# Scores of each group's first pair, second query block, as three products of rounded parts made by GpSimd

## The chip, the cores and the metric

One core of a Trainium2 chip. The metric is the device time of one execution in microseconds, the median of three runs.

## The reference

One transformer-like layer over 16 batches of 256 tokens with 128 features. What matters here is the attention:

```
xn = layernorm(x)
qkv = einsum('bse,ehd->bshd', xn, qkv_w) + qkv_b        # 16 heads, D = 64
logits = einsum('bqhd,bkhd->bhqk', q, k) / sqrt(64)
logits = where(tril, logits, very negative)
attn = einsum('bhqk,bkhd->bqhd', softmax(logits), v)
x + einsum('bqhd,hde->bqe', attn, out_w) + out_b + channel_mix(xn)
```

`channel_mix` is a small gated network on the same xn: sigmoid(xr W_r) * (relu(xk W_k)^2 W_v), with xr and xk mixed from a token and the one before it.

## The kernel before

The work goes in steps: one batch has STEPS = 4 of them (t = 0 to 3), and each step handles a group of 4 heads, that is 2 pairs of heads. q and k of a pair lie in one tile, one head in partitions 0 to 63 and the other in 64 to 127 (`HALVES`). Query block 0 (128 rows) sees 128 keys, query block 1 sees 256; a head's scores are thus 128 x 384 (`CAUSAL`), block 0 in columns 0 to 127 and block 1 in 128 to 383.

Every engine runs its own hand-written order of work for a step (`step_work`), and semaphores tie them. For step s:

- TensorE: the scores of both pairs of the step (`score_pair`, L482 to L494), two side jobs (projections to q, k, v, or parts of the channel mix, `side_work`, L428 to L480, by the table `JOBS`), the output projection of step s-3 (`out_work`), a third side job, the transposes of the probabilities of step s-1 (`turn_head`, L496), a fourth side job, the products with v of step s-2 (`pv_work`, L551).
- VectorE (L842): xnT_lo for t = 3 (L819), then for each head the masked scaled scores with their row maxima (`top_head`, L734, instruction L741), reciprocals of the row sums (L751), the in-place normalization of heads 0 and 2 (L758), copies of transposed probabilities (L767), the low part of the attention output (L770), and work for the channel mix and the layer norm.
- ScalarE (L682): exponentials (L664), evictions of the side jobs (q and k at L640), copies.
- GpSimd (L356): normalization of head 3 of step s-1, a few things that depend on t (t = 1: variance and inverse root, L360 and L363; t = 2: k_act and its high part, L366 and L368; t = 3: x_step, L372), normalization of head 1 of step s (L352, two instructions of 128 and 256 columns), then for t = 0 the parts of x_mix (L378 and L381), for t = 2 the low part of k_act (L386). Weights are split once, in the first steps.
- SyncE issues loads and the store.

The scores are f32 products; each f32 matmul shows as two MATMUL instructions in the trace. Most other projections are already three products of rounded parts: high x high, high x low, low x high (`split_product`, L421). The high part is a value rounded to float32r, the low part the difference from it. In the loop over batches 1 to 14 every engine runs the four steps as a body; batches 0 and 15 are written out.

The order of TensorE at the start of a step, cut:

```
for j in range(PAIRS_PER): score_pair(s, j)
side_work(s, 0); side_work(s, 1); out_work(s)
side_work(s, 2)
for k in range(GROUP): turn_head(s, k)
side_work(s, 3); pv_work(s)
```

Of the kernel before, what the change touches and what calls it, by code (L numbers as in the profile page):

```python
# [5 lines left out]
ALU = mybir.AluOpType  # L6
# [4 lines left out]
P = 128  # L11
# [53 lines left out]
class Step:  # L65
# [31 lines left out]
    def groups(self):  # L97
        return self.count(STEPS, self.t + 1)

    def values(self):  # L100
        return self.count(STEPS, 2 * (self.t // 2 + 1))

# [26 lines left out]
def build(nc, x, xT, qkv_w, qkv_b, out_w, out_b, w_r, w_k, w_v, mu_r, mu_k, outT):  # L129
    with ExitStack() as ctx:  # L130
        def sb(name, shape, dt=F32):
            return ctx.enter_context(nc.sbuf_tensor(name, shape, dt))
# [30 lines left out]
        xnT = sb("xnT", [E, 1 + TOKENS])  # L163
        xnT_hi, xnT_lo = sb("xnT_hi", [E, TOKENS], F32R), sb("xnT_lo", [E, TOKENS], F32R)
        qk = sb("qk", [P, PAIRS, 2 * TOKENS])
        v = sb("v", [P, QB, HEADS * D])
        x_res = sb("x_res", [E, TOKENS])
        x_step = sb("x_step", [E, TOKENS])
# [55 lines left out]

        side_done = {k: sem(f"side_{k}_done") for k in KINDS}
        qk_ready = sem("qk_ready")
        v_ready = sem("v_ready")
        step_done = sem("step_done")
        mix_done = sem("mix_done")
# [88 lines left out]
        @block.gpsimd  # L318
        def _(pool):
            pool.memset(y[:], 0.0).then_inc(y_free, 16)  # L320
            pool.memset(ident[:], 0.0).then_inc(mask_parts, 1)
            pool.memset(mask[:], 0.0).then_inc(mask_parts, 1)
            pool.memset(xnT[:, 0:1], 0.0).then_inc(mask_parts, 1)
            pool.memset(rsqrt_exp[:], -0.5).then_inc(consts_ready, 1)
            pool.memset(eps[:], EPS).then_inc(consts_ready, 1)
            pool.memset(ones[:], 1.0).then_inc(consts_ready, 1)
            pool.wait_ge(mask_parts, 3)
            pool.affine_select(out=ident[:], in_=ident[:], compare_op=ALU.not_equal, fill=1.0, base=0,
                               pattern=[[-1, P]], channel_multiplier=1).then_inc(consts_ready, 1)
            for diagonal in (slice(0, P), slice(CAUSAL - P, CAUSAL)):  # L330
                pool.affine_select(out=mask[:, diagonal], in_=mask[:, diagonal], compare_op=ALU.is_ge,
                                   fill=MASKED, base=0, pattern=[[-1, P]],
                                   channel_multiplier=1).then_inc(consts_ready, 1)
            pool.wait_ge(consts_ready, CONSTS)

            def split_weights(c):
                heads = CHUNKS[c]
                pool.wait_ge(qkv_w_in[c], 16)
                for n, w in enumerate((wq, wk, wv)):
                    pool.tensor_copy(w[0][:, heads, :], wqkv[:, heads, n * D:(n + 1) * D]).then_inc(hi_ready[c], 1)  # L340
                for n, w in enumerate((wq, wk, wv)):
                    pool.wait_ge(hi_ready[c], n + 1)
                    pool.tensor_tensor(w[1][:, heads, :], wqkv[:, heads, n * D:(n + 1) * D],
                                       w[0][:, heads, :].bitcast(F32), ALU.subtract).then_inc(weights_split[c], 1)

            def norm_head(s, k):
                if s.batch():
                    wait(pool, inv_done, s.heads(k))
                    for b, cols in enumerate(BLOCK_COLS):
                        block_probs = probs[:, s.t % 2, k, cols]  # L350
                        width = cols.stop - cols.start
                        last = pool.tensor_tensor(block_probs, block_probs,  # L352
                                                  inv_total[:, k, b:b + 1].to_broadcast([P, width]), ALU.mult)
                    last.then_inc(norm_pool, 1)

            def step_work(s):  # L356
                norm_head(s.back(1), 3)
                if s.t == 1 and s.batch(1):
                    wait(pool, mean_done, s.count(1, 2))
                    pool.tensor_tensor(var_eps[:], mean_var[:, :, 1], eps[:], ALU.add).then_inc(var_done, 1)  # L360
                    wait(pool, var_done, s.count(1, 2))
                    wait(pool, xn_done, s.count(1, 1))
                    pool.tensor_tensor(rstd[:], var_eps[:], rsqrt_exp[:], ALU.pow).then_inc(rstd_done, 1)  # L363
                if s.t == 2 and s.batch():
                    wait(pool, relu_done, s.count(1, 1))
                    pool.tensor_tensor(k_act[:], k_relu[:], k_relu[:], ALU.mult).then_inc(k_act_done, 1)  # L366
                    if not s.first_batch():
                        pool.tensor_tensor(k_act_hi[:], k_relu[:], k_relu[:], ALU.mult).then_inc(k_act_hi_done, 1)  # L368
                if s.t == 3 and s.batch(1):
                    wait(pool, xnT_done, s.count(1, 2))  # L370
                    wait(pool, mix_done, s.count(1, 1))
                    pool.tensor_tensor(x_step[:], xnT[:, 1:], xnT[:, 0:TOKENS],  # L372
                                       ALU.subtract).then_inc(step_done, 1)
                norm_head(s, 1)

                if s.t == 0 and s.batch() and not s.first_batch():
                    wait(pool, mix_done, s.count(1, 1))
                    pool.tensor_tensor(x_mix_hi[:], x_mix[:], ones[:].unsqueeze(2).to_broadcast([E, 2, TOKENS]),  # L378
                                       ALU.mult).then_inc(x_mix_hi_done, 1)
                    wait(pool, x_mix_hi_done, s.count(1, 0))  # L380
                    pool.tensor_tensor(x_mix_lo[:], x_mix[:], x_mix_hi[:].bitcast(F32),  # L381
                                       ALU.subtract).then_inc(x_mix_split, 1)
                if s.t == 2 and s.batch() and not s.first_batch():
                    wait(pool, k_act_done, s.count(1, 1))
                    wait(pool, k_act_hi_done, s.count(1, 0))
                    pool.tensor_tensor(k_act_lo[:], k_act[:], k_act_hi[:].bitcast(F32),  # L386
                                       ALU.subtract).then_inc(k_act_split, 1)
                if s.number() == 3:
                    pool.wait_ge(mix_in, 48)
                    for n, w in enumerate((wr_sb, wk_sb, wv_sb)):  # L390
                        pool.tensor_copy(mix_w[n][0][:], w[:]).then_inc(mix_w_hi_done, 1)
                    for n, w in enumerate((wr_sb, wk_sb, wv_sb)):
                        pool.wait_ge(mix_w_hi_done, n + 1)
                        pool.tensor_tensor(mix_w[n][1][:], w[:], mix_w[n][0][:].bitcast(F32),
                                           ALU.subtract).then_inc(mix_w_split, 1)
                if s.number() in (-1, 0):
                    split_weights(len(CHUNKS) - 1 + s.number())

                if s.number() == 1:
                    pool.wait_ge(wo_in, 16)  # L400
                    for pairs in WO_PIECES:
                        pool.tensor_copy(wo_parts[0][:, pairs, :], wo[:, pairs, :]).then_inc(wo_hi_done, 1)
                if s.number() == 2:
                    pool.wait_ge(wo_hi_done, len(WO_PIECES))
                    for pairs in WO_PIECES:
                        pool.tensor_tensor(wo_parts[1][:, pairs, :], wo[:, pairs, :],
                                           wo_parts[0][:, pairs, :].bitcast(F32), ALU.subtract).then_inc(wo_split, 1)

            run(pool, step_work)

        @block.tensor
        def _(pe):
# [69 lines left out]
            def score_pair(s, j):  # L482
                pair = PAIRS_PER * s.t + j
                wait(pe, qk_ready, s.count(PAIRS, pair + 1))
                before = s.back(2)
                for k in (2 * j, 2 * j + 1):
                    wait(pe, copied(k), before.copies(k))
                    if not before.batch():
                        wait(pe, masked_done, s.back(1).heads(k))
                for b, cols in ((1, BLOCK_COLS[1]), (0, BLOCK_COLS[0])):  # L490
                    for n, at in enumerate(HALVES):
                        mm = pe.matmul(ps_head[2 * j + n][:, cols], qk[at, pair, b * P:(b + 1) * P],  # L492
                                       qk[at, pair, TOKENS:TOKENS + (b + 1) * P], start=True, stop=True)
                mm.then_inc(scores_done, 1)  # L494
# [432 lines left out]
```

## Time and profile before

| what | value |
|---|---|
| median of 3 runs | 506.12 us (506.07 to 506.39) |
| profiled execution | 506.1 us, its span 504.3 us |
| TensorE busy | 498.5 us (99%) |
| VectorE, ScalarE busy | 433.0 and 432.2 us (86% each) |
| GpSimd busy | 227.5 us (45%), 420 instructions |
| granted TensorE clock | 1.00 |

The span runs from the first to the last instruction of the profiled execution; what lies around it is in the execution's own time. A busy share is an average over all stages. Timelines give starts from the span's start; records of one engine may overlap a little.

### The profile page before, as it was taken

To read this page: it belongs to the slowest core of one execution; us is meant where nothing else is said; L and a number is where in the kernel's file an instruction comes from. 1 tells how busy PE (TensorE), PEld (TensorE's weight loads), DVE (VectorE), ACT (ScalarE), POOL (GpSimd) and SP (SyncE) were. 2 spreads that over 40 slices of the span, in tenths; PEclk is the share of its full clock that TensorE was granted. 3 is DMA by queue.
4 is the path that set the end of the run, shared out by engine and by line. 5 is a ranking of instruction groups with operands and counts; after the bars stand their busy time and mean duration, and the time that the engine had idled before them with its cause. 6 is when DMAs were issued, how large, how long until landed. Compare 5 with 4: busy or idle time off the path is not lost.

```text
span 504.3 us, 16411 instructions
## 1 busy us (share of the span) xinstructions
PE 498.5 (99%) x4377; PEld 429.4 (85%) x4377; DVE 433.0 (86%) x2266; ACT 432.2 (86%) x1542; POOL 227.5 (45%) x420
## 2 busy tenths in 40 slices
PE   8999999999999999999999999999999999999997
PEld 7878888888888888888888888888888888888886
DVE  5998898898888888898888988988888988988876
ACT  5898898898898988988988988988989889889884
POOL 5774435354453444425444353544524444254441
DMA  6000000101001010010100001010010100100000
GB/s 213 14 2 2 23 10 0 31 0 31 0 0 31 0 31 0 0 31 0 31 0 21 10 0 31 0 31 0 0 31 0 31 0 0 31 0 21 3 22 12
DMA packets 11599, 8.78 MB, mean 17 GB/s; under 512 B 1472, under 2 KB 11072, under 8 KB 11584
## 3 DMA queue, kind: packets, MB, share of 16 engines
q1 hardware_dynamic: 11008, 8.59, 5.6%
q8 instruction: 7, 0.11, 0.1%
q10 hardware_dynamic: 576, 0.01, 0.1%
q14 instruction: 8, 0.07, 0.0%
HBM read 6.50 MB, written 2.10 MB: 17 GB/s over the span
## 4 chain that ended last, share of the span: by engine, by line
PE 96%; DVE 2%; issue 1%; ACT 1%; DMA 0%; POOL 0%; DVEq 0%; ACTq 0%; POOLq 0%
PE ps_side L424 32%; PE ps_head L492 19%; PE ps_attn L547 18%; PE ps_head L506 17%; PE ps_out L424 9%; PE ps_side L441 1%; DMA x_in<-x 0%; PE ps_side L547 0%; ACT qk L640 0%; DVE scores L741 0%; DVE probsT L767 0%; DVE xn L827 0%; DVE probs L758 0%; PE ps_out L537 0%; ACT probs L664 0%
## 5 line engine op out<-in xcount | busy, mean ns | idle before, releaser
L664 ACT ACTIVATE probs<-scores,neg_top 128x128 f32<-128x128 f32 (+1 forms) x512 | 229.5, 453 | 60.5 <-DVE neg_top L741 60.5
L352 POOL TENSOR_TENSOR probs<-probs,inv_total 128x128 f32<-128x128 f32 (+1 forms) x256 | 124.3, 506 | 232.0 <-DVE inv_total L751 232.0
L741 DVE CUSTOM_DVE_ANT_0 scores<-ps_head,mask 128x128 f32<-128x128 f32 (+1 forms) x512 | 156.9, 353 | 33.0 <-issue 32.9
L640 ACT ACTIVATE qk<-ps_side,bias 128x256 f32<-128x256 f32 x256 | 104.6, 460 | 0.7 <-PE ps_side L424 0.7
L767 DVE COPY probsT<-ps_head 128x384 f32<-128x384 f32 x191 | 97.0, 547 | 7.4 <-PE ps_head L506 4.0
L492 PE MATMUL ps_head<-qk 64*128 64x256 f32 (+1 forms) x1024 | 101.1, 337 | 0.6 <-ACT probsT L674 0.3
L664 ACT ACTIVATION_READ_ACCUMULATOR probs<-scores,neg_top 128x1 f32 x512 | 100.0, 195 | 0.0
L492 PEld LDWEIGHTS ps_head<-qk 64*128 64x128 f32 x1024 | 83.3, 187 | 17.6 <-issue 10.8
L547 PE MATMUL ps_attn<-probsT,v 128*64 128x256 f32 x992 | 94.3, 332 | 0.1
L506 PE MATMUL ps_head<-ident,probs 128*128 128x128 f32 x768 | 94.3, 273 | 0.0
L506 PEld LDWEIGHTS ps_head<-ident,probs 128*128 128x128 f32 x768 | 86.6, 141 | 4.5 <-issue 0.2
L547 PEld LDWEIGHTS ps_attn<-probsT,v 128*64 128x64 f32 x992 | 61.4, 136 | 30.9 <-DVE probsT L767 5.7
L758 DVE TENSOR_SCALAR probs<-probs,inv_total 128x128 f32<-128x128 f32 (+1 forms) x256 | 77.0, 343 | 2.9
L424 PE MATMUL ps_side<-xnT_hi,wq_hi 128*128 128x256 f32 x128 | 42.6, 333 | 0.6 <-ACT qk L640 0.5
L741 DVE DVE_READ_ACCUMULATOR2_ANT neg_top<- 128x1 f32 x512 | 42.6, 83 | 0.0
L770 DVE TENSOR_TENSOR attnT_lo<-ps_attn,attnT_hi 128x512 fp32r<-128x512 f32 x62 | 42.5, 686 | 0.0
L751 DVE RECIPROCAL inv_total<-total 128x2 f32<-128x2 f32 x256 | 40.0, 156 | 0.2 <-ACT probs L664 0.2
L680 ACT CAST attnT_hi<-ps_attn 128x512 fp32r<-128x512 f32 x62 | 36.9, 595 | 1.3 <-PE ps_attn L547 1.1
L424 PE MATMUL ps_out<-attnT_hi,wo_hi 128*128 128x256 f32 x128 | 37.9, 296 | 0.0
L424 PE MATMUL ps_side<-xnT_lo,wk_hi 128*128 128x256 f32 x128 | 36.0, 281 | 0.0
L424 PE MATMUL ps_side<-xnT_lo,wq_hi 128*128 128x256 f32 x128 | 36.0, 281 | 0.0
L424 PE MATMUL ps_out<-attnT_hi,wo_lo 128*128 128x256 f32 x128 | 36.0, 281 | 0.0
(115 smaller groups left out, 861.1 us busy)
## 6 DMA issues: line engine op xcount, KB each, us to landing
x_in<-x SPq DMA_DIRECT2D x16, 128.0 KB, 2.1
x_res<-xT SPq DMA_DIRECT2D x16, 128.0 KB, 2.2
outT<-y SPq DMA_DIRECT2D x16, 128.0 KB, 1.8
wqkv<-qkv_w SPq DMA_DIRECT2D x4, 384.0 KB, 6.0
wo<-out_w SPq DMA_DIRECT2D x1, 512.0 KB, 8.6
mix_wr<-w_r SPq DMA_DIRECT2D x1, 64.0 KB, 7.0
mix_wk<-w_k SPq DMA_DIRECT2D x1, 64.0 KB, 6.4
mix_wv<-w_v SPq DMA_DIRECT2D x1, 64.0 KB, 6.1
```

The source lines that it names most:

```text
L352: last = pool.tensor_tensor(block_probs, block_probs, inv_total[:, k, b:b + 1].to_broadcast([P, width]), ALU.mult)
L424: mm = pe.matmul(out, weights[a], acts[b], start=first and n == 0, stop=last and n == len(parts) - 1)
L492: mm = pe.matmul(ps_head[2 * j + n][:, cols], qk[at, pair, b * P:(b + 1) * P], qk[at, pair, TOKENS:TOKENS + (b + 1) * P], start=True, stop ...
L506: mm = pe.transpose(ps_head[k][:, cols], probs[:, u.t % 2, k, cols], ident[:])
L547: mm = pe.matmul(out[at, queries], v[:, b, h * D:(h + 1) * D], probsT[:, u.t % 2, 2 * j + n, cols], start=(b == 0), stop=(b == QB - 1))
L640: last = act.activation(qk[:, p, cols], out[:, cols], ACT.Identity, bias=bias[:, n, p:p + 1])
L664: last = act.activation(probs[:, s.t % 2, k, cols], scores[:, k, cols], ACT.Exp, bias=neg_top[:, k, b:b + 1], scale=-1.0, accum_out=total[ ...
L741: last = dve.tensor_tensor_reduce(scores[:, k, cols], ps_head[k][:, cols], mask[:, cols], -D ** -0.5, HIGHEST, ALU.add, ALU.min, neg_top[: ...
L751: dve.reciprocal(inv_total[:, k, :], total[:, k, :]).then_inc(inv_done, 1)
L758: last = dve.tensor_scalar(block_probs, block_probs, inv_total[:, k, b:b + 1], None, ALU.mult)
L767: dve.tensor_copy(probsT[:, u.t % 2, k, :], ps_head[k][:, 0:CAUSAL]).then_inc(probsT_dve, 1)
L770: dve.tensor_tensor(attnT_lo[:, u.slot(), cols], out, attnT_hi[:, u.slot(), cols].bitcast(F32), ALU.subtract).then_inc(attnT_split, 1)
```

## The change

Two tiles for the high and low parts of the query block 1 and key columns of each step's first pair, 384 columns for each t. GpSimd makes them for the step after the current one, from batch 1 on, behind the normalization of head 1. TensorE, from batch 1 on, waits for them ahead of pair 0's scores and computes query block 1 of this pair with three products per head; query block 0 of it and all of pair 1 stay f32.

```
+    def parts(self):
+        return self.count(STEPS, self.t + 1 - STEPS)
...
+        qk_parts = [sb(f"qk_{part}", [P, STEPS, CAUSAL], F32R) for part in ("hi", "lo")]
...
+            def split_pair(u):
+                if u.batch() and not u.first_batch():
+                    pair = PAIRS_PER * u.t
+                    wait(pool, qk_ready, u.count(PAIRS, pair + 1))
+                    pool.tensor_tensor(qk_parts[0][:, u.t, :], qk[:, pair, P:], ones[:].to_broadcast([P, CAUSAL]),
+                                       ALU.mult).then_inc(qk_hi_done, 1)
+                    wait(pool, qk_hi_done, u.parts())
+                    pool.tensor_tensor(qk_parts[1][:, u.t, :], qk[:, pair, P:], qk_parts[0][:, u.t, :].bitcast(F32),
+                                       ALU.subtract).then_inc(qk_split, 1)
...
                 norm_head(s, 1)
+                split_pair(s.back(-1))
 
                 if s.t == 0 and s.batch() and not s.first_batch():
...
+                rounded = j == 0 and not s.first_batch()
+                if rounded:
+                    wait(pe, qk_split, s.parts())
+                    for i, (a, c) in enumerate(((0, 0), (0, 1), (1, 0))):
+                        for n, at in enumerate(HALVES):
+                            pe.matmul(ps_head[n][:, BLOCK_COLS[1]], qk_parts[a][at, s.t, 0:P],
+                                      qk_parts[c][at, s.t, P:], start=(i == 0), stop=(i == 2))
                 for b, cols in ((1, BLOCK_COLS[1]), (0, BLOCK_COLS[0])):
                     for n, at in enumerate(HALVES):
+                        if rounded and b == 1:
+                            continue
```

## Rows read from the trace of the kernel before

**Rows 1.** The page: busy time by engine, share of the span, instructions.

```profile
PE 498.5 (99%) x4377; PEld 429.4 (85%) x4377; DVE 433.0 (86%) x2266; ACT 432.2 (86%) x1542; POOL 227.5 (45%) x420
```

**Rows 2.** The page: the chain that ended last, by engine.

```profile
PE 96%; DVE 2%; issue 1%; ACT 1%; DMA 0%; POOL 0%; DVEq 0%; ACTq 0%; POOLq 0%
```

**Rows 3.** Windows: one batch, busy time by engine, then granted clock, DMA share, GB/s.

```profile
251.46:282.06 30.60, 30.60 (x274) 26.39 (x272) 26.66 (x142) 26.81 (x98) 13.55 (x24) 1.00 0.04 13
```

**Rows 4.** Waits: GpSimd's normalizations; us in total, times, longest.

```profile
POOL probs L352 <- DVE inv_total L751: 232.0, 112, 4.0
```

**Rows 5.** Timeline of TensorE over one batch: start, us, line, tiles, shape, count.

```profile
251.46 1.58 PE L492 MATMUL ps_head<-qk 64*128 64x256 f32 x16
252.96 0.39 PE L424 MATMUL ps_side<-xnT_hi,wq_hi 128*128 128x256 f32 x1
253.19 0.28 PE L424 MATMUL ps_side<-xnT_lo,wq_hi 128*128 128x256 f32 x1
...
254.37 0.28 PE L424 MATMUL ps_side<-xnT_hi,wk_lo 128*128 128x256 f32 x1
...
259.61 1.58 PE L492 MATMUL ps_head<-qk 64*128 64x256 f32 x16
...
264.06 1.47 PE L506 MATMUL ps_head<-ident,probs 128*128 128x128 f32 x12
...
267.62 1.58 PE L492 MATMUL ps_head<-qk 64*128 64x256 f32 x16
...
272.04 1.47 PE L506 MATMUL ps_head<-ident,probs 128*128 128x128 f32 x12
273.35 0.38 PE L441 MATMUL ps_side<-ident,xn 128*128 128x128 f32 x2
...
275.11 1.58 PE L492 MATMUL ps_head<-qk 64*128 64x256 f32 x16
...
282.06 1.14 PE L492 MATMUL ps_head<-qk 64*128 64x256 f32 x10
```

**Rows 6.** Timeline of GpSimd over the same batch, the items late in each step.

```profile
257.56 0.97 POOL L352 TENSOR_TENSOR probs<-probs,inv_total 128x128 f32<-128x128 f32 x2 [3.19 <-DVE inv_total L751]
258.49 1.04 POOL L378 TENSOR_TENSOR x_mix_hi<-x_mix,ones 128x512 fp32r<-128x512 f32 x1
259.61 1.40 POOL L381 TENSOR_TENSOR x_mix_lo<-x_mix,x_mix_hi 128x512 fp32r<-128x512 f32 x1
...
265.43 0.97 POOL L352 TENSOR_TENSOR probs<-probs,inv_total 128x128 f32<-128x128 f32 x2
...
273.36 0.73 POOL L386 TENSOR_TENSOR k_act_lo<-k_act,k_act_hi 128x256 fp32r<-128x256 f32 x1
...
279.92 0.97 POOL L352 TENSOR_TENSOR probs<-probs,inv_total 128x128 f32<-128x128 f32 x2 [1.49 <-DVE inv_total L751]
```

**Rows 7.** Timeline of VectorE from the end of step 2 into step 3.

```profile
274.61 0.54 DVE L758 TENSOR_SCALAR probs<-probs,inv_total 128x128 f32<-128x128 f32 x2
275.50 0.43 DVE L819 TENSOR_TENSOR xnT_lo<-xnT,xnT_hi 128x256 fp32r<-128x256 f32 x1 [0.35 <-ACT xnT_hi L652]
276.09 0.29 DVE L741 CUSTOM_DVE_ANT_0 scores<-ps_head,mask 128x128 f32<-128x128 f32 x1 [0.16 <-issue]
...
279.68 0.16 DVE L751 RECIPROCAL inv_total<-total 128x2 f32<-128x2 f32 x1
```

**Rows 8.** Groups of GpSimd by shape: busy us, mean ns of one.

```profile
L352 POOL TENSOR_TENSOR probs<-probs,inv_total 128x256 f32<-128x256 f32 x128 | 78.5, 613 | 0.0
```

**Rows 9.** Timelines of GpSimd and of TensorE at the kernel's start.

```profile
0.74 0.31 POOL L320 MEMSET y<- 128x256 f32 x1 [0.29 <-POOLq L921]
...
1.11 4.25 PE L415 MATMUL ps_attn<-y 128*128 128x128 f32 x20 [1.11 <-POOL y L320]
```

**Rows 10.** Timelines of VectorE and GpSimd where both work on SBUF.

```profile
258.97 0.91 DVE L758 TENSOR_SCALAR probs<-probs,inv_total 128x128 f32<-128x128 f32 x2
...
28.11 2.84 POOL L406 TENSOR_TENSOR wo_lo<-wo,wo_hi 128x256 fp32r<-128x256 f32 x4
...
29.19 1.17 DVE L758 TENSOR_SCALAR probs<-probs,inv_total 128x128 f32<-128x128 f32 x2
```

More of the change, by code:

```diff
@@ L226, in build @@
         qk_ready = sem("qk_ready")
+        qk_hi_done = sem("qk_hi_done")
+        qk_split = sem("qk_split")
         v_ready = sem("v_ready")
```

## The prediction

> **What bounds the kernel now.** I read the page's busy shares first: TensorE is busy 99% of the span, VectorE and ScalarE 86%, GpSimd 45% [rows 1]. The chain that ended last agrees: 96% of it is TensorE's [rows 2]. A mean can hide stages, so next comes one batch of the steady state, 251.46 to 282.06 us: 30.60 us, TensorE busy for all of it at the full granted clock (1.00, so 2.4 GHz), GpSimd for 13.55 [rows 3]. Its idle time is nearly all spent waiting for VectorE's reciprocals, 232.0 us in 112 waits [rows 4]. So GpSimd seems to have room for more. That is an average; the question is where in a step the room lies.
>
> The timeline of TensorE [rows 5] gives the step starts, which are the starts of the score block: 251.46, 259.61, 267.62, 275.11 and 282.06, so steps t = 0 to 3 last 8.15, 8.01, 7.49 and 6.95 us. The timeline of GpSimd [rows 6] shows what it does late in each. Its second normalization, of head 1 of the current step, ends so that the next item starts at 258.49, 266.36, 273.36 and 280.85 (for t = 1 and 3 no item follows; it is 0.93 after the start of the two products, as in the other two steps). Counted from the step's start that is S = 7.03, 6.75, 5.74 and 5.74 us. From there to the next step's start GpSimd has only 1.12, 1.26, 1.75 and 1.21 us.
>
> **S hangs on TensorE's own step start.** In step 3 VectorE idles until the first scores arrive, 0.98 us after the step's start, then goes to the reciprocal of head 1 at 279.68 to 279.84, and GpSimd starts at 279.92 [rows 6, 7]. The order is scores, row maxima, exponentials, reciprocal, normalization, all of the same step, and behind VectorE's idle time nothing of it is a backlog. If TensorE starts a step later, S doesn't shrink.
>
> **The change, TensorE's side.** Removed in each of 60 steps (batches 1 to 15): the f32 scores of pair 0, query block 1, two instructions of 256 columns for each half. Twelve 128-column f32 instructions take 273.35 - 272.04 = 1.31 us, 0.109 each, so one of 256 columns takes 0.218 [rows 5]. The whole score block lasts 1.50 us (251.46 to 252.96) and holds per half four of 0.218 and four of 0.109, 1.31 us; both halves in sequence would be 2.6. So the halves run at the same time, and 2 x 0.218 = 0.436 us goes. Added: three products per half. The 256-column products of rounded parts start 0.118 apart (253.19 to 254.37 is ten) [rows 5]: 0.354 us if the halves still run side by side. Gain 0.08 us a step. No row has a 64-row product of rounded parts. Bounds: 0.109 apart, gain 0.11; halves in sequence, 6 x 0.118 = 0.71, a loss of 0.27. I take the overlap, since the nearest rows, the f32 halves, have it.
>
> **GpSimd's side.** Each step gets two instructions over 384 columns.
> - High part, a product with broadcast ones: 0.61 at 256 columns [rows 8] and 1.04 at 512 in the same form [rows 6]; halfway 0.83.
> - Wait for its semaphore: 258.49 + 1.04 = 259.53 to 259.61, 0.08 [rows 6].
> - Low part, a subtraction: 0.73 at 256, 1.40 at 512 [rows 6]. Halfway is 1.06; with the high part's slope from 256 it is 0.94. I take 1.03.
> Together 1.94 us. Then TensorE has to see the semaphore: after the first memset, 0.74 + 0.31, it starts at 1.11 [rows 9], 0.06.
>
> The GPSIMD Engine Reference of the Trainium skill (Performance versus the Vector engine) puts a two-input elementwise operation at about 2.6 cycles an element, at 1.2 GHz. Here the broadcast form grows by 0.43 us for 256 columns, 2.0 cycles, so the trace is below that rule. With the rule's slope for the high part its estimate would be 0.89, and the forecast would end 60 x 0.06 = 4 us higher; rows decide.
>
> **Where this work lies.** In the code the split for step s+1 stands behind the normalization of head 1 of step s in GpSimd's queue, and TensorE waits for it as the first thing of step s+1, with all its later work queued behind. So the next step can't start before S + 1.94 + 0.06 - 0.08 (the scores come out that much sooner, and S with them) = S + 1.92: 8.95, 8.67, 7.66 and 7.66 us, against 8.15, 8.01, 7.49 and 6.95. That is +0.80, +0.66, +0.17 and +0.71. GpSimd's idle time ahead of the normalization (3.19 us in t = 0, 1.49 in t = 3) stays unused. The inputs are no issue: the q and k of the next step's first pair are made in the first job of this step or earlier.
>
> What is pushed back behind the split: x_mix_hi and x_mix_lo of t = 0 (2.5 us) start with step 1 and end 2.5 into it, then the normalization of head 3, done at 3.4; its transposes come 4.45 into step 1 (264.06) [rows 5], so it is hidden by about 1 us. The k_act_lo of t = 2 runs to 0.7 us into step 3; its reader is the third side job, behind the score block's 1.50 us and two more jobs. No DMA and no SP work moves.
>
> One knock-on is not hidden. VectorE's in-place normalizations stretch when GpSimd is at work: the pair takes 0.54 us alone (274.61) and 0.91 beside x_mix_hi (258.97), ending the first just behind it; beside four wo_lo subtractions it takes 1.17, while these take 2.84, the 0.73 each of an undisturbed one less the overlap of records [rows 6, 7, 10]. So VectorE gives way and GpSimd hardly does. The same page of the Trainium skill (Specifications) says that GpSimd's SBUF interfaces are shared with VectorE, for VectorE instructions in a 2-port mode or with two SBUF inputs; the rows agree. In t = 2 the normalization at 274.61 (7.0 into the step) falls on the low part (6.65 to 7.68) and its second block on k_act_lo (to 8.4). xnT_lo, 0.43 us, then runs from 0.75 to 1.15 of step 3 and holds up the first maxima (due at 0.90) by some 0.2 us. So t = 3 costs +0.91. In the others the delayed VectorE work ends before the next maxima are due.
>
> **Sum.** 0.80 + 0.66 + 0.17 + 0.91 = 2.54 us a batch, x 15 = 38.1. In the last batch step 1 has no variance work on GpSimd, so S is 5.74 there and nothing waits: -0.74; the last step keeps its 0.08. About +37.2. The profiled execution took 506.1 us (span 504.3), the median is 506.12: no correction. 506.1 + 37.2 = **543.3 us**.
>
> **Rivals.**
> - The port costs more (0.10). If VectorE's normalizations and xn take the port ahead of the split, each split gets up to the 0.54 of a pair longer; 0.3 on average is 60 x 0.3 = 18, so 561. Against it: GpSimd's 2.84 for four.
> - The halves don't overlap for rounded parts (0.06): 0.35 more on the pair that the whole step hangs on, 60 x 0.35 = 21, so 564.
> - Faster (0.02): the split fits between the normalization and the next step. Then nothing is added and 60 x 0.08 goes, 501.2 us. It decides at a split of 1.12 + 0.08 - 0.06 = 1.14 us in t = 0, which leaves 0.53 for each 384-column instruction. For it: GpSimd is 55% idle. Against: 256 columns alone take 0.61. The case in which waits and gain cancel, 0.01, lies just beside.
> - The change doesn't do what it says: the waits are shorter since S shrinks once ScalarE and VectorE have spare time (0.04), by at most 0.3 us a step, 18 us less: 525. Rows 7 speak against it.
> - The clock falls to 1.2 GHz because TensorE idles 0.3 to 1.0 us in each step (0.02): far above 564. No row here shows it.
> The forecast has the rest, 0.75; its own bounds are no knock-on and a low part of 0.94 (543 - 3 - 5 = 535) and 1.06 with a full knock-on in two steps (548).
>
> **Numbers.** The range 534 to 560 takes the forecast's case and most of the port rival. A measurement of this kernel can tell about 0.2% from no change. Faster 0.02, within 0.2% 0.01, slower 0.97.
>
> **What would show it.** Right: step starts of TensorE 8.95, 8.67, 7.66 and 7.85 us apart (33.1 a batch); score matmuls waiting for GpSimd's low part, about 60 times 0.3 to 1.0 us; the two new groups at 0.83 and 1.03 us, on the chain that ended last; GpSimd near 340 us busy; VectorE and ScalarE's sums unchanged but for normalizations. Wrong: the low part above 1.2 us (port); the first pair's block longer than before (halves); no TensorE wait at the step's start (faster); the second normalization earlier than 4.7 us into steps 2 and 3.

## The result and the profile after

The changed kernel takes 545.93 us in the median against 506.35 for the kernel before, measured in turn: ratio 1.0784, 95% interval 1.0771 to 1.0798. That is 39.6 us more, where the forecast had 37.2 more. The span of its profiled execution is 543.9 us.

The page: busy time by engine, then the chain that ended last by engine (these answer to [rows 1] and [rows 2]).

```profile
PE 498.8 (92%) x4497; PEld 431.7 (79%) x4497; DVE 472.4 (87%) x2266; ACT 432.8 (80%) x1542; POOL 335.7 (62%) x540
...
POOL 46%; issue 41%; PE 6%; DVE 3%; ACT 1%; POOLq 1%; DMA 0%; DVEq 0%; ACTq 0%
```

TensorE's busy time is what it was (498.5), but it no longer fills the span, and its share of the chain fell from 96% to 6%. GpSimd is busy for only 62% of the span and still leads the chain: a busy share doesn't tell whether an engine bounds the kernel. The 41% called issue is time for which the profile shows no releaser; in each batch 3.15 us of it stand just ahead of GpSimd's normalization in step 0, which waits there for VectorE's reciprocal (3.19 us, below). So the chain is not GpSimd's work alone, but the whole way of a step from the scores to the normalization, with the split behind it.

Windows over one batch (columns as in [rows 3]):

```profile
270.91:304.21 33.30, 30.65 (x279) 26.55 (x280) 29.32 (x142) 26.85 (x96) 20.77 (x32) 1.00 0.04 12
```

A batch takes 33.30 us where it took 30.60; GpSimd has 7.2 us more in it, VectorE 2.7. The granted clock is still 1.00. Fifteen batches of 2.70 us more are 40.5; the last batch gives some of it back, since nothing waits in its step 1 (7.95 us, 8.02 before), as the prediction has it.

Timeline of TensorE over that batch, the first pair's score products (answers to [rows 5]):

```profile
270.91 0.39 PE L515 MATMUL ps_head<-qk_hi 64*128 64x256 f32 x2 [0.77 <-POOL qk_lo L372]
...
280.04 0.38 PE L515 MATMUL ps_head<-qk_hi 64*128 64x256 f32 x2 [0.98 <-POOL qk_lo L372]
280.23 0.31 PE L515 MATMUL ps_head<-qk_lo,qk_hi 64*128 64x256 f32 x2
280.35 0.31 PE L515 MATMUL ps_head<-qk_hi,qk_lo 64*128 64x256 f32 x2
...
288.74 0.39 PE L515 MATMUL ps_head<-qk_hi 64*128 64x256 f32 x2 [0.70 <-POOL qk_lo L372]
...
296.45 0.38 PE L515 MATMUL ps_head<-qk_hi 64*128 64x256 f32 x2 [0.20 <-POOL qk_lo L372]
...
304.21 0.39 PE L515 MATMUL ps_head<-qk_hi 64*128 64x256 f32 x2 [0.77 <-POOL qk_lo L372]
```

Each step begins with a wait for qk_lo. The steps t = 0 to 3 last 9.13, 8.70, 7.71 and 7.76 us. The two halves of a product stand in one row (x2): single records start 0.03 us apart or less, the second product 0.19 us behind the first and the third 0.12 behind the second. Rounded halves overlap as the f32 halves did.

Timeline of GpSimd, the items late in each step (answers to [rows 6]):

```profile
276.94 0.97 POOL L360 TENSOR_TENSOR probs<-probs,inv_total 128x128 f32<-128x128 f32 x2 [3.19 <-DVE inv_total L780]
277.87 0.83 POOL L369 TENSOR_TENSOR qk_hi<-qk,ones 128x384 fp32r<-128x384 f32 x1
278.78 1.12 POOL L372 TENSOR_TENSOR qk_lo<-qk,qk_hi 128x384 fp32r<-128x384 f32 x1
...
280.97 1.28 POOL L401 TENSOR_TENSOR x_mix_lo<-x_mix,x_mix_hi 128x512 fp32r<-128x512 f32 x1
...
286.70 0.82 POOL L369 TENSOR_TENSOR qk_hi<-qk,ones 128x384 fp32r<-128x384 f32 x1
287.60 0.99 POOL L372 TENSOR_TENSOR qk_lo<-qk,qk_hi 128x384 fp32r<-128x384 f32 x1
...
294.39 0.83 POOL L369 TENSOR_TENSOR qk_hi<-qk,ones 128x384 fp32r<-128x384 f32 x1
295.30 1.01 POOL L372 TENSOR_TENSOR qk_lo<-qk,qk_hi 128x384 fp32r<-128x384 f32 x1
...
302.16 0.83 POOL L369 TENSOR_TENSOR qk_hi<-qk,ones 128x384 fp32r<-128x384 f32 x1
303.06 1.09 POOL L372 TENSOR_TENSOR qk_lo<-qk,qk_hi 128x384 fp32r<-128x384 f32 x1
```

The split begins 277.87 - 270.91 = 6.96 us into step 0, then 6.66, 5.65 and 5.71 into the others. TensorE starts 0.06 to 0.15 us after the low part has ended: that ends at 279.90 and TensorE starts at 280.04, then 288.59 and 288.74. Ahead of the normalization in step 0 GpSimd has idled for 3.19 us.

Groups over the whole run, GpSimd's two new ones (busy us, mean ns of one):

```profile
L372 POOL TENSOR_TENSOR qk_lo<-qk,qk_hi 128x384 fp32r<-128x384 f32 x60 | 63.0, 1049 | 4.7
...
L369 POOL TENSOR_TENSOR qk_hi<-qk,ones 128x384 fp32r<-128x384 f32 x60 | 49.6, 827 | 0.0
```

Timeline of VectorE in steps 0 and 1 and at the end of step 2 (the row at 295.68 answers to the first of [rows 7]):

```profile
278.35 0.69 DVE L787 TENSOR_SCALAR probs<-probs,inv_total 128x128 f32<-128x128 f32 x2
...
286.70 1.98 DVE L856 TENSOR_SCALAR xn<-x_in,mean_var,rstd 128x128 f32<-128x128 f32 x2
...
295.30 0.47 DVE L863 SCALAR_TENSOR_TENSOR y<-ps_out,bo_all,rest 128x256 f32<-128x256 f32 x1
295.68 1.46 DVE L787 TENSOR_SCALAR probs<-probs,inv_total 128x128 f32<-128x128 f32 x2
297.06 0.41 DVE L848 TENSOR_TENSOR xnT_lo<-xnT,xnT_hi 128x256 fp32r<-128x256 f32 x1
```

The normalization of head 2 took 0.54 us there and takes 1.46; the two xn instructions, a mean of 0.34 each before, take 1.98 together. Single records end just behind GpSimd's: the first xn at 287.61, 0.08 behind the high part, the second at 288.68, 0.08 behind the low part. It also goes the other way, for less. In step 0 the pair's first normalization waits for the high part, and its second is already running, from 278.70 to 279.04, when the low part starts at 278.78: that low part takes 1.12. Beside xn, which waits, the low part takes 0.99. Over the whole run the low part took 0.99 to 1.01 us in steps 1 and 2, and 1.11 to 1.12 in step 0 and 1.09 in step 3, where a normalization was under way at its start; the first two of step 3 took 1.00. So in these rows what is already running finishes first. VectorE loses up to 0.8 us by it and GpSimd's low part 0.1.

### The profile page after: what moved, and what is told of

It reads as the page before. It is cut to its first block, busy times and chain, and to the rows that moved or that the text cites. A ratio compares the mean times of both kernels' runs of the same rounds, so it can differ in the third digit from the quotient of the medians.

```text
span 543.9 us, 16887 instructions
## 1 busy us (share of the span) xinstructions
PE 498.8 (92%) x4497; PEld 431.7 (79%) x4497; DVE 472.4 (87%) x2266; ACT 432.8 (80%) x1542; POOL 335.7 (62%) x540
## 2 busy tenths in 40 slices
DMA packets 11599, 8.78 MB, mean 16 GB/s; under 512 B 1472, under 2 KB 11072, under 8 KB 11584
## 4 chain that ended last, share of the span: by engine, by line
POOL 46%; issue 41%; PE 6%; DVE 3%; ACT 1%; POOLq 1%; DMA 0%; DVEq 0%; ACTq 0%
POOL probs L360 18%; POOL qk_hi L369 8%; POOL qk_lo L372 7%; POOL x_mix_hi L398 3%; PE ps_side L444 2%; POOL x_mix_lo L401 2%; POOL k_act_lo L406 2%; POOL k_act_hi L387 1%; POOL k_act L385 1%; POOL x_step L391 1%; POOL rstd L382 1%; PE ps_head L535 1%; POOLq L273 1%; DVE scores L770 1%; PE ps_head L521 1%
## 5 line engine op out<-in xcount | busy, mean ns | idle before, releaser
L770 DVE CUSTOM_DVE_ANT_0 scores<-ps_head,mask 128x128 f32<-128x128 f32 (+1 forms) x512 | 156.6, 351 | 37.2 <-issue 37.1
L787 DVE TENSOR_SCALAR probs<-probs,inv_total 128x128 f32<-128x128 f32 (+1 forms) x256 | 99.3, 429 | 2.9
L693 ACT ACTIVATION_READ_ACCUMULATOR probs<-scores,neg_top 128x1 f32 x512 | 101.1, 197 | 0.0
L521 PE MATMUL ps_head<-qk 64*128 64x128 f32 (+1 forms) x784 | 70.1, 308 | 0.6 <-ACT probsT L703 0.3
L521 PEld LDWEIGHTS ps_head<-qk 64*128 64x128 f32 x784 | 63.8, 187 | 2.8 <-ACT qk L669 1.2
L372 POOL TENSOR_TENSOR qk_lo<-qk,qk_hi 128x384 fp32r<-128x384 f32 x60 | 63.0, 1049 | 4.7
L515 PE MATMUL ps_head<-qk_hi 64*128 64x256 f32 x120 | 23.1, 371 | 39.1 <-POOL qk_lo L372 39.1
L515 PEld LDWEIGHTS ps_head<-qk_hi 64*128 64x128 f32 x120 | 12.5, 183 | 52.2 <-issue 38.3
L369 POOL TENSOR_TENSOR qk_hi<-qk,ones 128x384 fp32r<-128x384 f32 x60 | 49.6, 827 | 0.0
```

Of the source, the lines that this page charges most:

```text
L369: pool.tensor_tensor(qk_parts[0][:, u.t, :], qk[:, pair, P:], ones[:].to_broadcast([P, CAUSAL]), ALU.mult).then_inc(qk_hi_done, 1)
L372: pool.tensor_tensor(qk_parts[1][:, u.t, :], qk[:, pair, P:], qk_parts[0][:, u.t, :].bitcast(F32), ALU.subtract).then_inc(qk_split, 1)
L693: last = act.activation(probs[:, s.t % 2, k, cols], scores[:, k, cols], ACT.Exp, bias=neg_top[:, k, b:b + 1], scale=-1.0, accum_out=total[ ...
L770: last = dve.tensor_tensor_reduce(scores[:, k, cols], ps_head[k][:, cols], mask[:, cols], -D ** -0.5, HIGHEST, ALU.add, ALU.min, neg_top[: ...
L787: last = dve.tensor_scalar(block_probs, block_probs, inv_total[:, k, b:b + 1], None, ALU.mult)
```

## The experiments

Each was timed in turn with the kernel before, which took 506.37 us beside e1 to e8 and 506.23 beside e9.

### Is the wait the cost, the products, or the port?

**e1: parts made once.** The later parts are left out; the scores of the first pair's second query block are computed from ones.

```
-                split_pair(s.back(-1))
+                if s.number() in (1, 2):
+                    for t in range(STEPS):
+                        pool.tensor_copy(qk_parts[s.number() - 1][:, t, :],
+                                         ones[:].to_broadcast([P, CAUSAL])).then_inc(qk_split, 1)
...
-                    wait(pe, qk_split, s.parts())
+                    pe.wait_ge(qk_split, 2 * STEPS)
```

> Left out: the parts are ones, written once in batch 0, so GpSimd's 120 later instructions and the waits for them go; TensorE still does the three products. Theory A (the cost is TensorE waiting at each step's start for GpSimd's late split): about 501.5 us, that is 506.1 less 60 x 0.08. Theory B (the products of rounded parts over 64 rows are what is slow): stays near 530 to 546 us. Theory C (what costs is GpSimd's traffic at the port shared with VectorE): also about 501.5, so this run can't tell A from C.

Measured: 502.25 us, ratio 0.9919 (0.9904 to 0.9934), 4.1 us less. The three products are faster than f32, by 4.1/60 = 0.069 us a step rather than 0.08. That rules out theory B. GpSimd's work and the wait for it are both gone here, so this run can't tell theory A from C.

**e2: parts made, not read.** GpSimd works as in the changed kernel, TensorE computes f32 scores and waits only ahead of the transposes.

```
-                    wait(pe, qk_split, s.parts())
-                    for i, (a, c) in enumerate(((0, 0), (0, 1), (1, 0))):
...
+                if s.batch() and not s.first_batch():
+                    wait(pe, qk_split, s.parts())
                 for k in range(GROUP):
                     turn_head(s, k)
```

> GpSimd makes the parts as in the changed kernel, at the same place, but TensorE computes the f32 scores as before and waits for the parts only ahead of the transposes, where they are long done. Theory A: 506 to 508 us, since the port's delays of VectorE (up to 2 us on xn, 0.3 to 1.0 on a normalization) end before their readers come. Theory C: 530 us or more. Theory B: 506.

Measured: 511.58 us, ratio 1.0105 (1.0089 to 1.0120). Most of the 39.6 us is gone with the wait, but 5.2 us stay, more than theory A allowed. They come with GpSimd's work, without a wait for it. Theory C, which has 530 or more, falls. The timelines of TensorE and VectorE in e2 show where; step 2 begins at 270.29 and step 3 at 277.91:

```profile
269.03 1.98 DVE L852 TENSOR_SCALAR xn<-x_in,mean_var,rstd 128x128 f32<-128x128 f32 x2
...
272.59 0.68 DVE L795 TENSOR_TENSOR attnT_lo<-ps_attn,attnT_hi 128x512 fp32r<-128x512 f32 x1
...
278.81 0.41 DVE L844 TENSOR_TENSOR xnT_lo<-xnT,xnT_hi 128x256 fp32r<-128x256 f32 x1
```

```profile
270.29 1.58 PE L515 MATMUL ps_head<-qk 64*128 64x256 f32 x16
273.32 0.39 PE L444 MATMUL ps_out<-attnT_hi,wo_hi 128*128 128x256 f32 x1
...
277.91 1.58 PE L515 MATMUL ps_head<-qk 64*128 64x256 f32 x16
...
285.09 1.58 PE L515 MATMUL ps_head<-qk 64*128 64x256 f32 x16
```

VectorE comes late out of step 1, the low part of the attention output ends at 272.59 + 0.68 = 273.27, and the output projection's first product starts at 273.32. Steps 2 and 3 last 7.62 and 7.18 us, 0.13 and 0.23 more than before; 15 x 0.36 = 5.4 us accounts for it. The larger share, that of step 3, begins with what the prediction named: xnT_lo runs from 278.81 to 279.22, 0.90 to 1.31 us into the step, and the first maxima start at 1.24 instead of 0.98.

**e3: the wait, with f32 scores.** The products are f32, the wait at the step's start stays.

```
                     wait(pe, qk_split, s.parts())
-                    for i, (a, c) in enumerate(((0, 0), (0, 1), (1, 0))):
...
-                        if rounded and b == 1:
-                            continue
```

> The changed kernel with its wait at the step's start, but the scores of pair 0 in f32; GpSimd's parts are waited for and not read. Theory A: the chain of each step gets 0.08 us longer through the first pair, so 545.9 + 60 x 0.08 = 551 us, and step lengths of 9.21, 8.78, 7.79 and 7.84. Theory B: back to about 506 to 515. Theory C: 546, no slower than the changed kernel.

Measured: 548.38 us, ratio 1.0830 (1.0813 to 1.0847). The steps are 9.20, 8.78, 7.79 and 7.68 us: the first three each 0.07 to 0.08 longer than in the changed kernel, as theory A has it, and step 3 is 0.08 shorter. Two things make up the difference there. The f32 scores come later, so that xnT_lo is out of the way in time: the first maxima start 0.97 us into the step, as before the change, and the split at 5.72. And the low part is not held up:

```profile
304.72 0.99 POOL L372 TENSOR_TENSOR qk_lo<-qk,qk_hi 128x384 fp32r<-128x384 f32 x1
```

It takes 0.99 us where step 3 of the changed kernel has 1.09. There VectorE's normalization had started 0.04 us before the low part; here its record starts only 0.02 before, takes 1.10 us and ends just behind it. The split and the wait bring 42 us with no rounded product in the kernel. e2 has the same work on GpSimd and the same f32 scores, so 548.38 - 511.58 = 36.8 us of them are the wait at the step's start.

### Does every microsecond of the split count?

**e5: the low part made twice.**

```
+                                       ALU.subtract).then_inc(qk_low_first, 1)
+                    wait(pool, qk_low_first, u.parts())
+                    pool.tensor_tensor(qk_parts[1][:, u.t, :], qk[:, pair, P:], qk_parts[0][:, u.t, :].bitcast(F32),
                                        ALU.subtract).then_inc(qk_split, 1)
```

> The changed kernel, but GpSimd makes the low part twice, with a wait between: 1.01 to 1.12 us and 0.04 to 0.08 of waiting more in each split. Theory A (each step is as long as GpSimd's chain from its start): every microsecond shows, about 59 x 1.1 = 65 us more, 545.9 + 65 = 611 us, and steps of 10.2, 9.8, 8.8 and 8.9. Theory D (part of the wait is taken up by spare time that ScalarE and VectorE have by then): clearly less, under 590.

Measured: 613.83 us, ratio 1.2120 (1.2101 to 1.2138), 67.9 more than the changed kernel. Over one batch in mid-run the steps are 10.19, 9.82, 8.90 and 8.80 us, each 1.04 to 1.19 longer, by what the second low part and its wait take. Nothing of it is absorbed: a later step start moves GpSimd's own work of that step with it. Theory D falls.

### Where the split should stand

**e4: the split in GpSimd's idle time**, ahead of the normalization of head 1, in step 1 also ahead of the variance.

```
                 norm_head(s.back(1), 3)
+                if s.t == 1:
+                    split_pair(s.back(-1))
...
+                if s.t != 1:
+                    split_pair(s.back(-1))
                 norm_head(s, 1)
-                split_pair(s.back(-1))
```

> The same work, but GpSimd makes the parts ahead of the normalization of head 1 (in step 1 also ahead of the variance), in its idle time. Theory A: the split ends about 5.5 us into the step, TensorE waits no more, 501.5 us, up to 505 if VectorE's normalization of head 0, which now meets the split, delays the copies that the next scores wait for. Theory C: as much GpSimd traffic as before, so near 545. A time between 506 and 520 would say that VectorE's late copies have become the wait.

Measured: 506.68 us, ratio 1.0005 (0.9996 to 1.0014). Of the 39.6 us, 39.3 come back from the move of one call. But the rounded products' gain isn't seen, and the time lies above the 505 that theory A allowed. Steps 0, 2 and 3 are as in e1 (8.07, 7.43, 6.88), step 1 takes 8.26 where e1 has 7.93. Timelines of GpSimd, VectorE and TensorE in e4, from step 0 into step 1, which starts at 260.04:

```profile
256.49 1.06 POOL L372 TENSOR_TENSOR qk_lo<-qk,qk_hi 128x384 fp32r<-128x384 f32 x1
```

```profile
255.97 0.72 DVE L815 SCALAR_TENSOR_TENSOR rest<-gated,x_res 128x256 f32<-128x256 f32 x1
256.62 1.61 DVE L821 SCALAR_TENSOR_TENSOR x_mix<-x_step,mu,xnT 128x256 f32<-128x256 f32 x2
...
262.49 0.68 DVE L802 TENSOR_TENSOR attnT_lo<-ps_attn,attnT_hi 128x512 fp32r<-128x512 f32 x1
```

```profile
263.22 0.38 PE L447 MATMUL ps_out<-attnT_hi,wo_hi 128*128 128x256 f32 x1
```

In step 0 the split meets rest and x_mix, which took 0.42 and 0.88 us in the kernel before and take 0.72 and 1.61. VectorE leaves the step late, the low part of the attention output ends at 262.49 + 0.68 = 263.17, and the output projection starts at 263.22.

**e6: early in steps 1 to 3 only.**

```
-                if s.t != 1:
+                if s.t in (2, 3):
                     split_pair(s.back(-1))
                 norm_head(s, 1)
+                if s.t == 0:
+                    split_pair(s.back(-1))
```

> The split stands ahead of the normalization in steps 1 to 3, and behind it in step 0 as in the changed kernel. If the steps add up one by one: 9.1 for t = 0 as in the changed kernel, then 7.93, 7.43 and 6.88 as with the parts made once: 31.3 us a batch, 502.3 + 15 x 1.05 = 518 us. If the early split is costly in the other steps too: above 520.

Measured: 517.57 us, ratio 1.0223 (1.0207 to 1.0238), with steps of 9.12, 7.93, 7.43 and 6.88. The steps add up one by one, and the late split of step 0 alone brings 15.3 us over e1.

**e7: e4, and in step 1 the low part of the attention output ahead of head 1's maxima.**

```
+                if s.t == 1:
+                    split_attn(s)
                 top_head(s, 1)
-                split_attn(s)
+                if s.t != 1:
+                    split_attn(s)
```

> The early split, and in step 1 VectorE makes the low part of the attention output ahead of the scores of head 1. Theory: what the early split lost (506.7 where 501.5 was expected) is TensorE waiting in step 1 for this low part, as VectorE comes 0.3 us late out of step 0, where the split stood in the way of rest and x_mix. Then step 1 goes from 8.26 back to 7.93 us: 506.7 - 15 x 0.33 = 501.7 us. Rival: VectorE's lateness only moves to the next reader (exponentials of head 1, or the copies of probabilities), 505 to 507.

Measured: 504.64 us, ratio 0.9967 (0.9955 to 0.9979). Step 1 takes 8.14: of the 0.33 us, 0.12 came back. The output projection no longer waits (its wait total for VectorE falls from 6.6 to 2.6 us, as before), but the third side job and the transposes still start later than in e1, at 3.75 and 4.57 us of the step instead of 3.67 and 4.37. Both theory and rival held in part; what holds up these two isn't shown.

**e8: that reordering in the kernel before.** The diff is e7's second part.

> The kernel before with only that reordering of VectorE in step 1. Theory: nothing waits for the low part of the attention output there, so 506.4 us, within 0.1%. Rival: it helps or hurts by itself, over 1 us.

Measured: 506.45 us, ratio 1.0002 (0.9993 to 1.0011). By itself it does nothing.

**e9: the early split without the pair of step 1.** Its scores stay f32; GpSimd makes no parts in step 0.

```
-        return self.count(STEPS, self.t + 1 - STEPS)
+        return self.count(STEPS - 1, (1, None, 2, 3)[self.t] - (STEPS - 1))
...
-                if u.batch() and not u.first_batch():
+                if u.t != 1 and u.batch() and not u.first_batch():
...
-                rounded = j == 0 and not s.first_batch()
+                rounded = j == 0 and s.t != 1 and not s.first_batch()
```

> The early split, but not for the pair of step 1, whose scores stay f32; so GpSimd makes no parts in step 0, where they stood in the way of VectorE's rest and x_mix. Theory: steps of 8.07, 8.01, 7.43 and 6.88, 30.4 us a batch against 30.6 before: 506.4 - 15 x 0.22 = 503.1 us. Rival: VectorE's lateness comes from the splits in the other steps as well; then steps 2 to 0 are longer than that and the time is 504.6, as with the low part moved ahead, or more.

Measured: 503.03 us, ratio 0.9938 (0.9924 to 0.9951), against 506.23. The steps are 8.07, 8.01, 7.44 and 6.88. This beats both kernels and is the fastest one here that computes the whole reference. Rest and x_mix are back to a mean of 0.42 and 0.48 us; what delayed VectorE in e4 was the split of step 0.

## Why the prediction was right

**What bounds, and what S hangs on: right.** The split starts 6.96, 6.66, 5.65 and 5.71 us into the steps, forecast 6.95, 6.67, 5.66 and 5.66 (S less 0.08). e5 shows that S doesn't shrink when TensorE starts later.

**TensorE's gain: right in kind, 0.069 us a step instead of 0.08** (e1). The halves overlap; that rival falls.

**GpSimd's terms.** The high part took 0.83 (forecast 0.83), the wait 0.08. The low part took 1.05 in the mean (forecast 1.03), but as two sizes: 0.99 and 1.01 in steps 1 and 2, 1.12 and 1.09 in steps 0 and 3. The forecast lay between for a reason it didn't see: its row of 1.40 for 512 columns was itself held up by a normalization of VectorE. With only maxima beside it the same instruction takes 1.28 (at 280.97), and halfway from 0.73 to 1.28 is 1.01. The rule of about 2.6 cycles an element in the Trainium skill's GPSIMD Engine Reference (Performance versus the Vector engine) would, as an estimate, have given 0.89 for the high part; the measured 0.83 is what the rows of the kernel before gave by interpolation.

**The handover was mis-sized.** 0.06 us was taken from the kernel's first memset [rows 9]; from the low part's end to TensorE's row it is 0.14 or 0.15 in steps 1 to 3 and 0.06 in step 0. That is some 0.25 us a batch more.

**The knock-on in step 3 was mis-sized the other way.** xnT_lo ended at 297.06 + 0.41 = 297.47, 1.02 us into the step, not 1.15, and the first maxima began at 0.95, 0.06 late instead of 0.2. e3 shows the knock-on vanish when the scores come later.

Together, against the forecast, step 0 was 0.18 longer, step 1 0.03, step 2 0.05, and step 3 0.10 shorter: 0.16 a batch, 2.4 us in fifteen. The handover and the low part of step 0 went one way and the knock-on the other, so part of the closeness is luck. At the ends two more misses nearly cancel: the last batch's step 2 went from 7.27 to 7.72 us, 0.45 more instead of 0.17, and step 3 of the first batch from 7.24 to 7.93, 0.69 instead of 0.91. The base was 0.25 higher, 506.35 instead of 506.1.

**What the prediction passed over.** It held that VectorE's other delays end before anybody needs them. In the changed kernel that is so, but only because each step waits anyway: with the wait gone they cost 5.2 us in e2, and 4.4 in e4 against e1. The port rival was thus wrong in size and right that the port has a price: it gave GpSimd's split 0.3 us more on average, and the low part's mean of 1.05 is 0.06 above the undisturbed 0.99, some 3 us in 60 splits.

**The faster rival** needed a split of 1.14 us; it measured 2.0. Its figure of 501.2 was near what e1 (502.25) reached without the split.

## What to carry to other kernels

Work handed to an engine that idles half the time costs nothing only if its place in that engine's queue is inside the idle time. Count from the consumer's start to where the item stands, and ask whether that distance moves along when the consumer slips; if it does, every microsecond over shows once a step. Moved ahead of a step's last item, the same work cost 4.4 us (e4 against e1) instead of 43.7, and what was left hung on which of VectorE's instructions it met at the shared port: choose the place by them. e9, which spared rest and x_mix, came out 3.2 us ahead of the kernel before.

## What the runs showed of the hardware

The granted clock in e5 was 1.00 up to 300 us and then fell. Windows over that run (columns as in [rows 3]):

```profile
200.00:300.00 100.00, 82.35 (x755) 71.89 (x757) 82.42 (x384) 71.65 (x259) 67.56 (x99) 1.00 0.04 12
300.00:400.00 100.00, 81.39 (x739) 70.58 (x735) 80.22 (x368) 70.02 (x249) 65.93 (x93) 0.98 0.03 8
400.00:500.00 100.00, 85.17 (x733) 74.27 (x733) 82.86 (x380) 72.68 (x260) 65.67 (x96) 0.95 0.04 12
500.00:600.00 100.00, 86.51 (x749) 74.96 (x745) 76.84 (x369) 70.54 (x251) 65.94 (x95) 0.93 0.03 10
```

TensorE waits 1.4 to 2.1 us at nearly every step's start in e5, against 0.2 to 1.0 in the changed kernel, whose clock stayed at 1.00. A mean below 1.00 is a stretch that is partly at 1.2 instead of 2.4 GHz. Nearly all of it was hidden in TensorE's spare time: the wait at the next step's start shrank to about 0.7 us where the clock was down. Only some steps of the last three batches became longer, by some 2 us in all. What decides between the two levels wasn't tried.

VectorE's stretching is uneven. Instructions that read PSUM kept their times next to GpSimd's work: y took 0.47 us at 295.30, beside the low part, and has a mean of 0.47 over the run; the maxima of 128 and 256 columns took 0.28 and 0.42 beside x_mix_lo of 280.97. Of those within SBUF the normalizations, xn, rest and x_mix waited until the running GpSimd instruction had ended. The reciprocals of two columns didn't: one took 0.15 us at 278.16, beside the high part, as elsewhere. The Trainium skill's GPSIMD Engine Reference (Specifications) names 2-port modes and two SBUF inputs; the runs agree, with rest from 0.42 to 0.70 and x_mix from 0.48 to 0.82 us in the mean (e4), both with two SBUF inputs.
